# The folded chain of image 0 in a bank of its own, and image 2's statistics shared out anew, in a fused attention and convolution kernel

## The chip, the cores and the metric

The kernel runs on one core of one Trainium2 chip. The metric is the device time of one execution in microseconds, as the median of several executions; less is better. The profile is one separate execution.

## What is computed

For each of 8 images x (128 channels by 128x128 pixels) there are two layers, each with a group norm over 32 groups and a residual:

```python
# layer 0
n = gn(x); q, k, v = split(w_qkv @ n)            # 4 heads of 32 channels
k = softmax(k, axis=pixels)
context = k @ v.T                                 # 32x32 per head, over 16384 pixels
x1 = x + w_out @ (context.T @ q) + b_out
# layer 1
y = x1 + conv3x3(gn(x1), weight)
```

Since everything between x and x1 is linear in the pixels once the context is known, x1 is A x plus an offset for a 128x128 matrix A, and the 3x3 convolution of the normalised x1 is a 3x3 convolution of x with weights composed from A.

## The kernel before

An image is cut into 16 blocks of 1024 pixels; the blocks are numbered through (image 1 holds blocks 16 to 31). For a block, TensorE (PE) makes the keys (`key`), VectorE (DVE) takes their running maximum and copies them (`max`), ScalarE (ACT) the exponential (`exp`), PE turns it in two halves (`turn`), ACT moves each half out (`evict`), PE multiplies it with the turned pixels (`gram`), and DVE adds that to a sum (`add_gram`). Beside it PE makes the second moments of x from high and low parts (`split_high` on ACT, `split_low` on DVE, `cov` on PE for two blocks at a time, `add_cov` on DVE).

When an image's 16 blocks are done, its gram matrix is taken through a *chain* of nine small steps: PE makes step n (`chain`), DVE takes it up (`fold` n+1), and each waits for the other. The chain of image 0 runs in blocks 16, 17 and 18, three steps in each. Then in block 19 the weights of the convolution are composed (`compose`, `weights_high`, `weights_low`), and from there three convolution units per block (`unit`, nine products of 512 columns each) of image 0 run beside image 1's attention. Units, their inputs (`high`, `low`, `far`, `near`, ...) and outputs (`far_sums`, `near_sums`, `origin`, `edge`) follow the same pattern to the end of the kernel.

The order is written out by hand: `step_events(q)` gives one list of events for image q, every engine walks through the same list and does its own. An engine never passes an event of its own that waits. Waits are semaphore counts. Until block `FIRST_PARTED` (18) a key is a native float32 product; after it the operands are parted into high and low float32r numbers (`key_high` on ACT, `key_low` on DVE) and three products made.

PSUM is full: three banks for the units (`conv_ps`), two for keys and two for turned halves (`wide_ps`), and one, `gram_ps`, that the gram product, the moments, the chain's matrix (`mat_ps`) and the chain's vectors (`vec_ps`) share. So each of these waits until DVE has taken the last one out of the bank:

```python
if q and b < LAG:
    pe.wait_ge(*((chain_in, CHAIN * (q - 1) + 3), (chain_in, CHAIN * (q - 1) + 6), (var1_ready, q))[b])
```

The sums of x and of its squares that the group norm of image i needs (`stat`) are made one image ahead, 16 blocks of them; `load_stat` on the SyncE (SP) queue brings the block's pixels into one of two places of `x_pair`. Image 2's are shared: DVE takes the odd blocks, ACT the even ones. From image 3 on ACT has all.

Of the kernel before, what the change touches and what calls it, by code (L numbers as in the profile page):

```python
# [11 lines left out]
EPS = 1e-5  # L12
# [29 lines left out]
FIRST_PARTED = BLOCKS + 2  # L42
# [103 lines left out]

def stat_events(q, b):


    i, at = (q + 1, (b + 4,)) if b < 12 else (q + 2, (b - 12,))  # L150
    if q == 1 and b < 4:

        at = (2 * b,) if b < LAG else (2 * b, 2 * b + 1)
    return [event for j in at for event in (("stat", i, j), ("load_stat", BLOCKS * (i - 1) + j + 2))] if i < IMAGES else []


def first_step_events():
# [3 lines left out]
    for b in range(BLOCKS):  # L161
# [14 lines left out]
        for _ in range(FIRST_STATS[b]):  # L176
# [4 lines left out]
            ("load_turned", BLOCKS - 1 + TURNED), ("fold", 0, 0), ("pivot", 2)]  # L181
    return out


def step_events(q):
# [31 lines left out]
    for b in range(BLOCKS):  # L217
# [13 lines left out]
        if chained:  # L231
            chain(3 * b)
            out += [("stat", 2, 2 * b + 1), ("load_stat", BLOCKS + 2 * b + 3)] if q == 1 else []
# [8 lines left out]
        if composes:  # L242
            out.extend(compose_events(p, (3, 4, 5)))
        out += [("turn", s, 1), ("load", s + RING)]
# [29 lines left out]
def build(nc, x, x_turned, w_key, w_value, w_query, w_out, b_out, w_top, w_middle, w_bottom, identity, group_mean, head_mask, out):  # L274
# [3 lines left out]
    with ctx:  # L278
# [113 lines left out]
        mat_ps, cov_ps, vec_ps = gram_ps[:, 0:CH], gram_ps[:, 2 * CH:4 * CH], gram_ps[:, 192:192 + 32]  # L392
        MEANS, GROUP, VAR1, TAP_SUMS, MEAN, VAR = 0, 2, 3, 4, 13, 14
# [245 lines left out]
        def _(pe):  # L639
# [89 lines left out]
            def gram_product(s):  # L729
# [6 lines left out]
                if q and b < LAG:  # L736
                    pe.wait_ge(*((chain_in, CHAIN * (q - 1) + 3), (chain_in, CHAIN * (q - 1) + 6), (var1_ready, q))[b])
# [14 lines left out]
            def moment_product(q, n):  # L752
# [27 lines left out]
            def column(n, w, source):  # L780
                return pe.matmul(vec_ps[:, n:n + 1], w, source, start=True, stop=True)  # L781

            def chain(p, n):
                pe.wait_ge(chain_in, CHAIN * p + n + 1)
                if p == 0 and n == 1:
                    pe.wait_ge(chain_weights_loaded, 16 * 4)

                if p + 1 == IMAGES:

                    pe.wait_ge(cov_added, groups_until(IMAGES) - 1)  # L790
                elif n % 3 == 1:
# [3 lines left out]
                if n == 0:  # L795
                    last = pe.transpose(mat_ps, gram[:, 1:GRAM], ident[:, :])
                elif n == 1:
                    last = pe.matmul(mat_ps, wv_sb[:, :], chain_sb[:, :], start=True, stop=True)
                elif n == 2:
                    last = pe.matmul(mat_ps, chain_sb[:, :], wo_sb[:, :], start=True, stop=True)  # L800
                elif n == 3:
                    last = pe.matmul(mat_ps, wq_sb[:, :], chain_sb[:, :], start=True, stop=True)
                elif n == 4:
                    pe.transpose(mat_ps, a_full[:, :], ident[:, :])
                    last = pe.matmul(vec_ps[:, MEANS:MEANS + 2], a_full[:, :], means[:, p % 2, :], start=True, stop=True)
                elif n == 5:
                    last = column(GROUP, gmat[:, :], x1_means[:, :])
                elif n == 6:
                    pe.wait_ge(second_ready, p + 1)
                    last = pe.matmul(mat_ps, a_full[:, :], second[:, :], start=True, stop=True)  # L810
                elif n == 7:
                    last = column(VAR1, gmat[:, :], square_mean[:, :])
# [78 lines left out]
        def _(act):  # L891
# [44 lines left out]
            def statistics(i, j):  # L936

                n = BLOCKS * (i - 1) + j
                summed = n - BLOCKS + 1 - (BLOCKS // 2 if i > 2 else j // 2)
                if j == 0:  # L940
# [3 lines left out]
                               accum_out=x_sums[:, 0, j:j + 1]).then_inc(stat_summed, 1)  # L944
                act.wait_ge(stat_summed, summed)
                act.activation(x_pair[:, n % 2, :], x_pair[:, n % 2, :], ACT.Square,
                               accum_out=x_sums[:, 1, j:j + 1]).then_inc(stat_done[n % 2], 1)
# [36 lines left out]
            def step(q):  # L984
                for what, *at in step_events(q):
# [8 lines left out]
                    elif what == "stat":  # L994
                        if at[0] > 2 or at[0] == 2 and at[1] % 2 == 0:
# [25 lines left out]
        def _(dve):  # L1021
# [31 lines left out]
            def statistics(i, j):  # L1053

                dve.wait_ge(pair_loaded[j % 2], 16 * ((BLOCKS * (i - 1) + j) // 2 + 1))
                for h in range(2):
                    n = 2 * (j if i == 1 else j // 2) + h
# [9 lines left out]
            def shared_moments():  # L1067
# [4 lines left out]
                dve.reduce_sum(totals[:, :], x_sums[:, :, 0:BLOCKS:2], axis=mybir.AxisListType.X)  # L1072
# [112 lines left out]
            def fold(p, n):  # L1185
                now = p % 2
                mean, scale = means[:, now, 0:1], rstd[:, now:now + 1]
# [272 lines left out]
```

## Time and profile before

| | us |
|---|---|
| median of 3 executions | 1635.42 |
| lowest, highest | 1633.93, 1635.60 |
| the profiled execution | 1634.44 |
| its span on the core | 1632.6 |
| PE busy | 1589.8 (97%) |
| DVE busy | 1503.4 (92%) |
| ACT busy | 1139.7 (70%) |

The span goes from the first to the last instruction of the core. PE's busy time is modelled from pipelined matmuls, so 97% doesn't say that 97% of its peak is used; gaps in it are real.

### The profile page before, as it was taken

What the parts mean: (1) busy time and instruction counts of PE and PEld (TensorE: products, weight loads), DVE (VectorE), ACT (ScalarE), POOL (GpSimd) and SP (SyncE); (2) the same over time, 40 slices, a digit from 0 to 9 for tenths busy, and PEclk for the clock granted to TensorE, in tenths of its full rate; (3) what the DMA queues carried; (4) which work ended last, traced back from release to release, by engine and by line L of the source; (5) the groups of instructions that cost most, each with busy time, mean ns of one, the idle gap of its engine ahead of it and who ended that gap; (6) DMA issues with size and microseconds to landing.
All of it is one profiled execution on the core that took longest, in us unless ns stands there. A gap on an engine that the chain in (4) does not pass through costs nothing.

```text
span 1632.6 us, 25426 instructions
## 1 busy us (share of the span) xinstructions
PE 1589.8 (97%) x8860; PEld 1325.1 (81%) x8860; DVE 1503.4 (92%) x2230; ACT 1139.7 (70%) x1768; POOL 84.9 (5%) x92
## 2 busy tenths in 40 slices
PE   8887999999999999999999999999999999999998
PEld 7666888888888888888888888888888888888665
DVE  5767799998999999999999989999899999999997
ACT  3455777777888788877888778887787656664432
POOL 2000000100001000010000000010000100000000
PEclk9998999999999999999999999999999999999999
DMA  9976489777889779887888869887788866875686
GB/s 332 318 260 223 144 289 286 250 260 225 297 277 288 228 262 296 261 277 234 263 287 279 277 204 304 274 269 260 222 299 253 249 190 208 248 204 171 205 240 157
DMA packets 87148, 411.13 MB, mean 252 GB/s; under 512 B 9712, under 2 KB 14064, under 8 KB 62704
## 3 DMA queue, kind: packets, MB, share of 16 engines
q1 hardware_dynamic: 77376, 343.25, 58.4%
q0 software_dynamic: 9072, 66.06, 20.2%
q8 instruction: 74, 1.21, 0.3%
q14 instruction: 50, 0.41, 0.1%
q10 hardware_dynamic: 576, 0.20, 0.0%
HBM read 275.25 MB, written 133.17 MB: 250 GB/s over the span
## 4 chain that ended last, share of the span: by engine, by line
PE 77%; DVE 16%; issue 5%; DMA 1%; ACT 1%; DVEq 0%; ACTq 0%
PE conv_ps L641 13%; PE conv_ps L643 13%; PE conv_ps L642 13%; PE gram_ps L748 10%; PE gram_ps L776 6%; PE wide_ps L725 5%; PE wide_ps L641 3%; PE wide_ps L642 3%; PE conv_ps L696 3%; PE wide_ps L643 3%; DVE win_lo L1298 2%; DVE x_parts L1155 2%; PE gram_ps L781 1%; PE wide_ps L714 1%; DMA x_pair<-in_x 1%
## 5 line engine op out<-in xcount | busy, mean ns | idle before, releaser
L641 PE MATMUL conv_ps<-win_hi,wc_hi 128*128 128x512 f32 x1104 | 464.0, 420 | 0.0
L643 PE MATMUL conv_ps<-win_hi,wc_lo 128*128 128x512 f32 x1104 | 440.2, 399 | 0.0
L642 PE MATMUL conv_ps<-win_lo,wc_hi 128*128 128x512 f32 x1104 | 440.1, 399 | 0.0
L921 ACT ACTIVATE et<-wide_ps 128x512 f32<-128x512 f32 x256 | 152.0, 594 | 195.3 <-PE wide_ps L725 194.8
L748 PEld LDWEIGHTS gram_ps<-xt,et 128*128 128x128 f32 x2048 | 248.3, 192 | 15.0 <-issue 4.2
L748 PE MATMUL gram_ps<-xt,et 128*128 128x129 f32 x2048 | 251.8, 275 | 2.6 <-issue 1.6
L643 PEld LDWEIGHTS conv_ps<-win_hi,wc_lo 128*128 128x128 f32 x1104 | 207.8, 188 | 52.5
L642 PEld LDWEIGHTS conv_ps<-win_lo,wc_hi 128*128 128x128 f32 x1104 | 208.9, 189 | 41.6 <-issue 1.9
L641 PEld LDWEIGHTS conv_ps<-win_hi,wc_hi 128*128 128x128 f32 x1104 | 208.2, 189 | 42.3 <-issue 1.9
L953 ACT ACTIVATE win_hi<-points 128x1024 fp32r<-128x1024 f32 x184 | 195.1, 1060 | 60.3 <-DVE points L1293 46.0
L1298 DVE TENSOR_TENSOR win_lo<-points,win_hi 128x1024 fp32r<-128x1024 f32 x184 | 224.3, 1219 | 3.7 <-ACT win_hi L953 3.7
L1139 DVE TENSOR_SCALAR_CACHE_REDUCE e_block<-wide_ps,neg_max 128x1024 f32<-128x1024 f32 x128 | 163.6, 1278 | 12.4 <-PE wide_ps L714 12.4
L909 ACT ACTIVATE e_block<-wide_ps,neg_max 128x1024 f32<-128x1024 f32 x128 | 142.9, 1117 | 45.1 <-DVE e_block L1139 44.6
L934 ACT ACTIVATE key_hi<-x_ring 128x1024 fp32r<-128x1024 f32 x110 | 116.6, 1060 | 60.6 <-PE wide_ps L643 59.5
L725 PE MATMUL wide_ps<-ident,e_block 128*128 128x128 f32 x1024 | 156.1, 275 | 2.6 <-ACT e_block L909 2.6
L725 PEld LDWEIGHTS wide_ps<-ident,e_block 128*128 128x128 f32 x1024 | 126.8, 143 | 35.3 <-issue 10.3
L1155 DVE TENSOR_TENSOR x_parts<-xt,x_parts 128x1024 fp32r<-128x1024 f32 x118 | 143.8, 1219 | 12.5 <-ACT x_parts L928 12.5
L1161 DVE TENSOR_TENSOR key_lo<-x_ring,key_hi 128x1024 fp32r<-128x1024 f32 x110 | 134.0, 1218 | 0.0
L928 ACT ACTIVATE x_parts<-xt 128x1024 fp32r<-128x1024 f32 x118 | 124.7, 1057 | 4.3 <-PE gram_ps L776 4.3
L776 PEld LDWEIGHTS gram_ps<-x_parts 128*128 128x128 f32 x928 | 118.3, 189 | 10.7 <-issue 4.3
L776 PE MATMUL gram_ps<-x_parts 128*128 128x256 f32 x928 | 121.8, 284 | 3.0 <-DVE square_mean L1222 1.2
L1420 POOL DMA_DIRECT2D out<-stage x63 | 55.2, 876 | 1243.4 <-DVE stage L1336 1231.3
(191 smaller groups left out, 2309.3 us busy)
## 6 DMA issues: line engine op xcount, KB each, us to landing
xt<-in_x_turned SPq DMA_DIRECT2D x128, 516.0 KB, 3.8
x_ring<-in_x SPq DMA_DIRECT2D x128, 512.0 KB, 7.9
out<-far_sum SPq DMA_DIRECT2D x63, 1024.0 KB, 6.2
out<-stage POOLq DMA_DIRECT2D x63, 1024.0 KB, 11.8
x_pair<-in_x SPq DMA_DIRECT2D x114, 512.0 KB, 7.4
x_tile<-in_x SPq DMA_DIRECT2D x48, 1152.0 KB, 5.5
x_tile<-in_x SPq DMA_DIRECT2D x16, 1088.0 KB, 5.1
x_tile<-in_x SPq DMA_DIRECT2D x4, 512.0 KB, 12.0
```

The lines of the kernel that those rows point to most:

```text
L641: pe.matmul(ps_out, w_hi, m_hi, start=start, stop=False)
L642: pe.matmul(ps_out, w_hi, m_lo, start=False, stop=False)
L643: return pe.matmul(ps_out, w_lo, m_hi, start=False, stop=stop)
L725: last = pe.transpose(et_banks[h][:, i * 128:(i + 1) * 128], e_block[:, s % 2, h * HALF + i * 128:h * HALF + (i + 1) * 128], ident[:, :])
L748: last = pe.matmul(gram_ps[:, 0:GRAM], et[:, s % 2, h, i, :], xt[:, s % TURNED, SUB * h + i, :], start=(h == 0 and i == 0), stop=(h == 1 a ...
L776: last = pe.matmul(moments_ps, x_parts[:, s % 2, i, 0, :], x_parts[:, s % 2, i, :, :].rearrange("n k c -> n (k c)"), start=start, stop=stop)
L909: act.activation(e_block[:, s % 2, :], key_ps, ACT.Exp, bias=neg_max[:, b % 4:b % 4 + 1], scale=-1.0).then_inc(exp_ready, 1)
L921: act.activation(et[:, s % 2, h, :, :], et_banks[h].rearrange("n (s c) -> n s c", c=CH), ACT.Identity).then_inc(et_ready, 1)
L953: act.activation(inner(pair_of(win_hi, pair)), pair_of(points, pair), ACT.Identity).then_inc(win_hi_ready, 1)
L1139: dve.tensor_scalar(e_block[:, s % 2, :], key_ps, 1.0, neg_max[:, before:before + 1], ALU.mult, ALU.min, accum_out=neg_max[:, b % 4:b % 4 ...
L1155: dve.tensor_tensor(x_parts[:, s % 2, :, 1, :], xt[:, s % TURNED, :, 1:GRAM], x_parts[:, s % 2, :, 0, :].bitcast(f32), ALU.subtract).then_ ...
L1298: dve.tensor_tensor(inner(pair_of(win_lo, pair)), pair_of(points, pair), inner(pair_of(win_hi, pair)).bitcast(f32), ALU.subtract).then_inc ...
```

## The change

In image 1's first three blocks, while no unit uses them, the chain of image 0 gets bank 2 of `conv_ps` for steps 0 to 7; their waits for the gram bank, and the gram and moment products' waits for the chain, go. The events of these blocks are written in a new list, in which both halves of a block are turned first, the key of the next block comes after the moments, and `add_cov` and `max` come after the second fold. Step 8, nine products of one column, moves from block 18 to block 19, behind the composing. The first parted key moves from block 18 to block 21, so three keys become native products and three `key_high` and `key_low` go. DVE takes image 2's statistics of blocks 0, 1, 2, 5, 8, 11, 14 and 15, ACT the other eight, none of them in blocks 16 to 18.

```diff
-FIRST_PARTED = BLOCKS + 2
+FIRST_PARTED = BLOCKS + 5
...
+SHARED_ODD = (0, 1, 2, 5, 8, 11, 14, 15)
+SHARED_EVEN = (3, 4, 6, 7, 9, 10, 12, 13)
+SECOND_STATS = ((0,), (1,), (2,), (3,), (4, 5), (6,), (7, 8), (9,), (10, 11), (12,), (13, 14), (15,))
...
-    if q == 1 and b < 4:
-
-        at = (2 * b,) if b < LAG else (2 * b, 2 * b + 1)
+    if q == 1 and b < 12:
+        at = SECOND_STATS[b]
...
+    for b in range(LAG):
+        s = BLOCKS + b
+        out += [("turn", s, 0), ("evict", s, 0), ("turn", s, 1), ("evict", s, 1)]
+        chain(3 * b)
+        moments = moment_events(1, b)
+        out += [("cov", *at) for at in moments]
+        out += [("key", s + 1), ("load", s + RING)]
+        out += stat_events(1, b)
+        chain(3 * b + 1)
+        out += [("add_cov", *at) for at in moments] + ([("second", 0)] if b == 0 else [])
+        out += [("max", s + 1), ("gram", s), ("add_gram", s), ("exp", s + 1), ("split_high", s)]
+        if b < LAG - 1:
+            chain(3 * b + 2)
+        else:
+            out.append(("root", 0))
+        out += [("split_low", s), ("load_turned", s + TURNED)]
+        out += FIRST_TILE.get((1, b), [])
...
             out.extend(compose_events(p, (3, 4, 5)))
+            if q == 1:
+                chain(CHAIN - 1)
...
+        first_mat_ps, first_vec_ps = conv_ps[:, 2, 0:CH], conv_ps[:, 2, 192:192 + 32]
...
-                if q and b < LAG:
+                if q > 1 and b < LAG:
...
+                elif q == 0 and follower == BLOCKS or q == 1 and follower <= LAG:
+
+                    pass
...
+                mat, vec = (first_mat_ps, first_vec_ps) if p == 0 and n < CHAIN - 1 else (mat_ps, vec_ps)
```

How the order moves. PE, from the key ahead of the chain through block 16, before (L796, L798, L800 are chain steps 0, 1, 2; L776 the moments; L714 and L641 to L643 keys; L725 turned halves; L748 gram):

```order
L725 MATMUL wide_ps<-ident,e_block 128x128 x4
L714 MATMUL wide_ps<-x_ring,wk_now 128x512 x2
L796 MATMUL gram_ps<-ident,gram 128x128
L776 MATMUL gram_ps<-x_parts 128x256 x16
L725 MATMUL wide_ps<-ident,e_block 128x128 x4
L798 MATMUL gram_ps<-native_win,wv_sb 128x128
L748 MATMUL gram_ps<-xt,et 128x129 x8
L800 MATMUL gram_ps<-wo_sb,native_win 128x128
L725 MATMUL wide_ps<-ident,e_block 128x128 x4
```

And in the change, where the same things have L841, L843, L845, L817, L752, L763 and L786:

```order
L763 MATMUL wide_ps<-ident,e_block 128x128 x8
L841 MATMUL conv_ps<-ident,gram 128x128
L817 MATMUL gram_ps<-x_parts 128x256 x16
L752 MATMUL wide_ps<-x_ring,wk_now 128x512 x2
L843 MATMUL conv_ps<-native_win,wv_sb 128x128
L786 MATMUL gram_ps<-xt,et 128x129 x8
L845 MATMUL conv_ps<-wo_sb,native_win 128x128
L763 MATMUL wide_ps<-ident,e_block 128x128 x8
```

The key of block 17 stood ahead of chain step 0; it now stands behind the moments and ahead of step 1, and both turned halves stand ahead of step 0.

DVE in the same block, before (L1197 and L1199 are folds 1 and 2, L1177 `add_cov`, L1139 `max`, L1161 `key_low`, L1146 `add_gram`, L1155 `split_low`):

```order
L1197 TENSOR_SCALAR native_win<-gram_ps,means,rstd 128x128
L1058 BN_STATS x_stats<-x_pair 128x6 x2
L1177 TENSOR_TENSOR cov<-cov,gram_ps 128x256
L1182 SCALAR_TENSOR_TENSOR native_win<-cov 128x128
L1199 TENSOR_TENSOR native_win<-gram_ps,mask 128x128
L1139 TENSOR_SCALAR e_block,neg_max<-wide_ps,neg_max 128x1024
L1161 TENSOR_TENSOR key_lo<-x_ring,key_hi 128x1024
L1146 COPY gram<-gram_ps 128x129
```

And in the change:

```order
L1244 TENSOR_SCALAR native_win<-conv_ps,means,rstd 128x128
L1104 BN_STATS x_stats<-x_pair 128x6 x2
L1246 TENSOR_TENSOR native_win<-conv_ps,mask 128x128
L1223 TENSOR_TENSOR cov<-cov,gram_ps 128x256
L1228 SCALAR_TENSOR_TENSOR native_win<-cov 128x128
L1185 TENSOR_SCALAR e_block,neg_max<-wide_ps,neg_max 128x1024
L1192 COPY gram<-gram_ps 128x129
L1248 COPY native_win<-conv_ps 128x128
```

`add_cov` now stands behind fold 2, so behind the key on PE; `key_low` is gone, and fold 3 (L1248) stands ahead of `split_low`.

DVE at the end of block 26, before (L1298 `low`, L1293 `ends`, L1336 `edge`):

```order
L1155 TENSOR_TENSOR x_parts<-xt,x_parts 128x8x128
L1326 TENSOR_TENSOR stage<-stage,conv_ps 128x4x128
L1298 TENSOR_TENSOR win_lo<-points,win_hi 128x8x128
L1293 SCALAR_TENSOR_TENSOR points<-diffs 128x1024
L1336 TENSOR_TENSOR stage<-stage,conv_ps 128x4x128
L1250 TENSOR_TENSOR diffs<-x_tile 128x1024
```

And in the change:

```order
L1201 TENSOR_TENSOR x_parts<-xt,x_parts 128x8x128
L1373 TENSOR_TENSOR stage<-stage,conv_ps 128x4x128
L1345 TENSOR_TENSOR win_lo<-points,win_hi 128x8x128
L1340 SCALAR_TENSOR_TENSOR points<-diffs 128x1024
L1104 BN_STATS x_stats<-x_pair 128x6 x2
L1383 TENSOR_TENSOR stage<-stage,conv_ps 128x4x128
L1297 TENSOR_TENSOR diffs<-x_tile 128x1024
```

A pair of statistics instructions (L1104) stands there now. The one at the end of block 27 is in both kernels; before, those of blocks 21, 23 and 25 stood where the change has those of 20, 22 and 24, and block 19 had one more.

## Rows read from the trace of the kernel before

**Rows 1.** Page: span, busy time by engine.

```profile
span 1632.6 us, 25426 instructions
...
PE 1589.8 (97%) x8860; PEld 1325.1 (81%) x8860; DVE 1503.4 (92%) x2230; ACT 1139.7 (70%) x1768; POOL 84.9 (5%) x92
```

**Rows 2.** Window of 20 us; busy us of each engine, granted clock, DMA share, GB/s.

```profile
140.00:160.00 20.00, 14.26 (x71) 12.33 (x71) 12.39 (x27) 13.51 (x21) 0.00 (x0) 0.74 0.58 185
```

**Rows 3.** Timeline of PE, blocks 16 to 19: start us, us, instruction, [idle before <- released by].

```profile
130.81 0.60 PE L725 MATMUL wide_ps<-ident,e_block 128*128 128x128 f32 x4
...
134.28 2.14 PE L776 MATMUL gram_ps<-x_parts 128*128 128x256 f32 x16 [0.97 <-DVE native_win L1197]
...
138.09 2.02 PE L748 MATMUL gram_ps<-xt,et 128*128 128x129 f32 x16 [0.60 <-ACT et L921]
...
146.19 0.48 PE L804 MATMUL gram_ps<-ident,native_win 128*128 128x128 f32 x1 [2.40 <-DVE native_win L1203]
...
148.05 3.78 PE L748 MATMUL gram_ps<-xt,et 128*128 128x129 f32 x16 [1.17 <-issue]
...
157.68 2.15 PE L776 MATMUL gram_ps<-x_parts 128*128 128x256 f32 x16 [1.16 <-DVE square_mean L1222]
...
164.89 0.58 PE L781 MATMUL gram_ps<-offset_dev,base 128*128 128x1 f32 x4 [1.66 <-DVE gram L1150]
...
176.44 0.47 PE L641 MATMUL conv_ps<-win_hi,wc_hi 128*128 128x512 f32 x1
```

**Rows 4.** Timeline of DVE, same blocks.

```profile
132.63 0.29 DVE L1195 TENSOR_SCALAR gram<-gram,denom_inv 128x128 f32<-128x128 f32 x1
...
144.65 1.23 DVE L1298 TENSOR_TENSOR win_lo<-points,win_hi 128x1024 fp32r<-128x1024 f32 x1 [1.83 <-ACT win_hi L953]
...
146.05 1.28 DVE L1058 BATCH_NORM_STATS2 x_stats<-x_pair 128x6 f32<-128x512 f32 x2
...
147.75 1.28 DVE L1139 TENSOR_SCALAR_CACHE_REDUCE e_block<-wide_ps,neg_max 128x1024 f32<-128x1024 f32 x1
...
152.14 1.22 DVE L1155 TENSOR_TENSOR x_parts<-xt,x_parts 128x1024 fp32r<-128x1024 f32 x1
...
163.74 0.75 DVE L1241 SCALAR_TENSOR_TENSOR wc_made<-tap_ident,std,base 128x512 f32<-128x512 f32 x1
```

**Rows 5.** Timeline of ACT, same blocks.

```profile
143.57 1.04 ACT L953 ACTIVATE win_hi<-points 128x1024 fp32r<-128x1024 f32 x1
...
149.07 1.11 ACT L909 ACTIVATE e_block<-wide_ps,neg_max 128x1024 f32<-128x1024 f32 x1 [2.54 <-DVE e_block L1139]
```

**Rows 6.** Timeline of PE: a native key product; the last composed units.

```profile
124.37 1.88 PE L714 MATMUL wide_ps<-x_ring,wk_now 128*128 128x512 f32 x4
...
174.66 1.46 PE L661 MATMUL conv_ps<-base,a_dev 128*128 128x384 f32 x4
```

**Rows 7.** Windows of 4 us.

```profile
144.00:148.00 4.00, 0.70 (x3) 0.61 (x3) 3.32 (x9) 2.53 (x4) 0.00 (x0) 0.72 0.67 247
148.00:152.00 4.00, 3.78 (x16) 3.51 (x16) 2.30 (x4) 2.93 (x4) 0.00 (x0) 0.50 0.80 262
164.00:168.00 4.00, 3.11 (x21) 3.14 (x22) 2.17 (x6) 3.73 (x6) 0.00 (x0) 0.78 0.20 47
```

**Rows 8.** Timeline of DVE, blocks 23 to 28.

```profile
230.43 0.34 DVE L1150 SCALAR_TENSOR_TENSOR gram<-gram,alpha,gram_ps 128x129 f32<-128x129 f32 x1
...
253.36 0.35 DVE L1150 SCALAR_TENSOR_TENSOR gram<-gram,alpha,gram_ps 128x129 f32<-128x129 f32 x1
...
280.02 1.29 DVE L1058 BATCH_NORM_STATS2 x_stats<-x_pair 128x6 f32<-128x512 f32 x2
```

**Rows 9.** Timeline of ACT, block 24.

```profile
237.47 0.60 ACT L921 ACTIVATE et<-wide_ps 128x512 f32<-128x512 f32 x1 [1.61 <-PE wide_ps L725]
```

**Rows 10.** Timeline of PE, block 29.

```profile
291.55 0.47 PE L641 MATMUL wide_ps<-key_hi,wk_hi 128*128 128x512 f32 x1 [1.69 <-DVE key_lo L1161]
```

**Rows 11.** Window in image 2, block 35.

```profile
367.00:370.00 3.00, 3.00 (x14) 2.59 (x13) 2.93 (x7) 1.25 (x4) 0.90 (x1) 0.60 0.40 140
```

More of the change, by code:

```diff
@@ L181, in first_step_events, with second_step_blocks, chain @@
             ("load_turned", BLOCKS - 1 + TURNED), ("fold", 0, 0), ("pivot", 2)]
+    return out
+def second_step_blocks():
+    out = []
+    def chain(n):
+        out.extend([("chain", 0, n), ("fold", 0, n + 1)])
+    for b in range(LAG):
[15 more added lines that the diff above has]
+        out += FIRST_TILE.get((1, b), [])
     return out
@@ L216, in step_events @@
         return first_step_events()
-    for b in range(BLOCKS):
+    if q == 1:
+        out += second_step_blocks()
+    for b in range(LAG if q == 1 else 0, BLOCKS):
         s = BLOCKS * q + b
@@ L232, in step_events @@
             chain(3 * b)
-            out += [("stat", 2, 2 * b + 1), ("load_stat", BLOCKS + 2 * b + 3)] if q == 1 else []
         if q + 1 < IMAGES:
@@ L790, in chain @@
                     pe.wait_ge(cov_added, groups_until(IMAGES) - 1)
+                elif p == 0 and n < CHAIN - 1:
+                    pass
                 elif n % 3 == 1:
@@ L938, in statistics @@
                 n = BLOCKS * (i - 1) + j
-                summed = n - BLOCKS + 1 - (BLOCKS // 2 if i > 2 else j // 2)
-                if j == 0:
+                column = j if i > 2 else SHARED_EVEN.index(j)
+                summed = BLOCKS * (i - 2) + j + 1 - BLOCKS // 2 if i > 2 else column + 1
+                if column == 0:
                     act.wait_ge(pivot_ready, i - 1)
@@ L994, in step @@
                     elif what == "stat":
-                        if at[0] > 2 or at[0] == 2 and at[1] % 2 == 0:
+                        if at[0] > 2 or at[0] == 2 and at[1] in SHARED_EVEN:
                             statistics(*at)
@@ L1056, in statistics @@
                 for h in range(2):
-                    n = 2 * (j if i == 1 else j // 2) + h
+                    n = 2 * (j if i == 1 else SHARED_ODD.index(j)) + h
                     ins = dve.bn_stats(x_stats[:, 6 * n:6 * n + 6], x_pair[:, j % 2, h * HALF:(h + 1) * HALF])
@@ L1186, in fold @@
                 now = p % 2
+                mat, vec = (first_mat_ps, first_vec_ps) if p == 0 and n < CHAIN else (mat_ps, vec_ps)
                 mean, scale = means[:, now, 0:1], rstd[:, now:now + 1]
@@ L1217, in fold @@
                 elif n == 7:
-                    then(form_ready, p + 1, dve.scalar_tensor_tensor(out=form[:, :], in0=mat_ps, scalar=1.0 / PIXELS,
+                    then(form_ready, p + 1, dve.scalar_tensor_tensor(out=form[:, :], in0=mat, scalar=1.0 / PIXELS,
                                                                      in1=a_rows[:, :], op0=ALU.mult, op1=ALU.mult))
@@ L1361, in step @@
                     elif what == "stat":
-                        if at[0] == 1 or at[0] == 2 and at[1] % 2:
+                        if at[0] == 1 or at[0] == 2 and at[1] in SHARED_ODD:
                             statistics(*at)
```

45 lines of the change are left out of this document (23 added, 22 removed).

## The prediction

> **What bounds the kernel now.** I read the page first, to see which engine fills the span: PE is busy for 97% of it and DVE for 92% [rows 1], so a stage is worth its gain on whichever of the two ends last there. Then the windows of 20 us, to find where they are not full. Nearly everywhere after 180 us PE has 19.6 to 20 of 20 us; the exception is the first part of image 1, where PE has 14.26 us of the 20 from 140 on, DVE 12.39, and PE's granted clock is 0.74 [rows 2]. That is where the change works. Then the timeline of each engine over blocks 16 to 19, to see what every gap waits for. From the turned half of block 16 at 130.81 to the first unit at 176.44 there are 45.6 us [rows 3]. The gaps there are the chain's: the moments wait 0.97 us for fold 1, since they share its bank; chain step 4 waits 2.40 us for fold 4, which itself stands behind a `win_lo` on DVE that waited 1.83 us for ACT [rows 3, 4]; the gram product of block 17 waits 1.17 us for fold 5; the moments at 157.68 wait 1.16 us for fold 7; the nine columns of step 8 wait 1.66 us [rows 3]. The thin stretches also cost clock: the mean granted clock is 0.72 in 144 to 148, 0.50 in 148 to 152 and 0.78 in 164 to 168 (1.0 is 2.4 GHz, 0.50 is 1.2 GHz) [rows 7], and a gram product takes 3.78 us there against 2.02 us [rows 3].
>
> **Blocks 16 to 19 in the new order.** I lay the events out from the end of fold 0, which doesn't move: 132.92 [rows 4]. Durations are those of the rows at full clock; a small fold or chain step takes 0.15 to 0.6 us in the same stretch, and I give each its share.
>
> Block 16. Chain step 0 (0.3) and the moments (2.14 [rows 3]), which no longer wait, end at 135.4. The key is native and takes 1.88 [rows 6], to 137.3. Step 1 (0.5) ends at 137.8, fold 2 (0.3) at 138.1, and only then DVE takes `add_cov` (0.4), for which the gram product waits: 138.5. That product started at 138.09 before [rows 3]. So nothing is won here: the wait for the bank has become a wait for a fold behind a key. `second`, then `max` (1.28 [rows 4]) end at 140.1, `exp` (1.11 [rows 5]) at 141.3, and the turned halves of block 17 start.
>
> Block 17. ACT has `split_high` and `high` (1.04 each [rows 5]), to 143.4; DVE's `low` (1.23) ends at 144.8, fold 4 at 145.15, a pair of statistics (1.28 [rows 4]) at 146.4, fold 5 at 147.0, `max` at 148.3, `exp` at 149.45. PE has steps 3 and 4 and a native key beside this and starts the gram product at 145.9; before, 148.05 [rows 3]. ACT's gain is the statistics it no longer has and `key_high`, DVE's is `key_low` (each over 1 us a block).
>
> Block 18. `high` on ACT ends at 151.8, and `split_low` (1.22 [rows 4]) at 152.0, which the moments wait for. Moments 2.15, key 1.88, step 7, folds 8 and `add_cov` (0.5) bring the gram product to 157.1, with 2.02 its end to 159.1. `add_gram` (0.35), then the scaled weights, whose last part takes 0.75 [rows 4] and all 1.2, to 160.7.
>
> Block 19. Six composed units: two took 1.46 [rows 6], and those of two products are a little shorter, so 6 x 0.7 = 4.2; the key 1.9; then the columns: 4 of 18 took 0.58 [rows 3] with their overlap, so between 18 x 0.11 = 2.0 and 18 x 0.145 = 2.6 us, I take 2.2 as they start without a wait; one turned half 0.5. The first unit starts at 160.7 + 4.2 + 1.9 + 2.2 + 0.5 = 169.5, against 176.44: **6.9 us earlier**. Nothing else is late there: DVE's `low` ends at 163.2, ahead of the first copies of the weights' low part. On the SP queue the ring load now stands ahead of the statistics' load, and `load_turned` behind fold 3; each lands blocks before its use.
>
> The price of the native keys is in these sums. Their cover is thin: PE has some 80% of the stretch.
>
> **The statistics.** From block 20 on DVE runs without a gap: its `add_gram` of blocks 23 and 25 start at 230.43 and 253.36 [rows 8], 22.93 us for two blocks, and what it does between them adds up to that. A pair of statistics costs it 1.29 less 0.1 of overlap, 1.2 us [rows 8]. The change moves three of them one block ahead, which leaves every sum of two blocks the same, but it takes the one out of block 19, where DVE still has slack, and puts one at the end of block 26, where it has none. So DVE reaches block 28 1.2 us later against PE. PE already waits there, 1.69 us for DVE's `key_low` before the key of block 30 [rows 10], so the 1.2 is paid whole. Lower bound 0, if DVE had slack in 27; it shows none. ACT's three more, about 2.4 us each, go into blocks 21, 23 and 25, ahead of an ACT that idles 1.61 us before a turned half in the next block and about 1 us before the half ahead of it [rows 9]: hidden; without that cover it would be 2.4 less 1.6, 0.8 us a time.
>
> **The clock.** The sum above takes full clock throughout. Before, it fell twice here. In the new order PE is still thin twice: from 148.3 to 152.0 it has only two turned halves and a chain step, some 1.4 us; and the columns of step 8 now stand right ahead of the units. In image 2 the clock fell behind such columns with PE otherwise full: 0.60 over 367 to 370 [rows 11]. And the wait in block 28 grows from 1.7 to 2.9 us. The price of one fall is that of a gram product in one: 3.78 - 2.02 = 1.8 us [rows 3]. From none (0) to three (5.4), I take one, 1.8, since the thin places are shorter than the 2.4 us of gap followed by 1.17 that brought the first fall.
>
> **Sum.** 6.9 - 1.2 - 1.8 = 3.9 us. On the profiled execution's own 1634.44 that is 1630.5. That execution lies 1.0 under the median, 1635.42, and on the median's scale it is **1631.5**.
>
> **Rivals.**
>
> No fall of the clock: 6.9 - 1.2 = 5.7 us, 1629.7. For it: no wait over 1.5 us is left on PE in blocks 16 to 19. Against it: rows 11, where there was no long wait either. 28%.
>
> PE and DVE in step. With a pair of statistics at the end of an even block, DVE is 1.2 us later through the odd one, where PE waits for `key_low` of the block after next; I read 0.8 us of slack there, so 0.4 us of wait. I take it as absorbed, as PE waits for `add_cov` one block later anyway. If it isn't, and ACT's extra 0.8 comes out too, four pairs of blocks pay 0.4 to 1.2 each, 3 us more: 0.9 us of gain, 1634.5. 14%.
>
> The change doesn't do what it says: the chain leaves the bank, but each fold still waits behind DVE's long copies and PE's longer keys, as block 16 shows, so blocks 17 and 18 also end where they did, and what is left is the higher clock, twice 1.8, less the statistics' 1.2 and some: about 2 us, 1633.4. Against it: DVE loses three `key_low` and ACT as many `key_high` and three statistics in these blocks. 10%.
>
> The other side: the clock falls at 148 and doesn't come back before the units. Then block 18 and 19 run at half of it: moments +2, key +1.9, gram +1.8, a second key +1.9, composing +3, columns and turned halves +2, about 12 us less the 2 that wait on DVE anyway: 10. 5.7 - 10 = -4.3, slower, 1639.7. It decides from 5.7 us of such cost, some 11 us of PE's work at the low clock. For it: the fall at 145.8 lasted about 10 us, since a thin order doesn't raise the clock again. Against it: the moments and the key behind it are 4 us without a gap. 6%. The Trainium skill (TensorE: Matmul & The Clock Gate, Part 1) holds that the low clock is the default state and that activity releases it, which speaks for this rival; the trace agrees that thin work at 0.50 stays there from 148 to 152.
>
> **How the numbers follow.** The forecast with one fall has 42%, the others 28, 14, 10 and 6. A measurement of this kernel can tell about 0.2%, 3.3 us. One fall, at 3.9, lies just over that; with 1 us either way for the hand-laid order I give it three in four of being over: 0.32. With nearly all of no fall, 0.28, and a little of the others: faster 0.62. Slower 0.06. The same: 0.32. The range reaches from no fall and unpaid statistics, 6.9 + 0.7 us of gain, 1627.8, to the rival in step, 1634.5, with 0.3 for the scatter of the runs: 1634.8. It leaves out the slow rival and the far ends, some 15 in 100.
>
> **What the profile after would show.** The gram product of block 16 starts at 138.3 to 138.8 and that of block 17 at about 146; the first unit at 169 to 170. Clock 1.00 from 132 to 148; if it shows 0.5 for more than 4 us before the units, the clock term was too small. `add_gram` of blocks 23 to 25 still 22.9 apart. PE's wait before the key of block 30 at 2.7 to 3.0 us; if it stays at 1.7 the statistics' term was wrong. From block 31 on everything is the same, only earlier. What would make it wrong: a chain step that DVE reaches late, since three events in a row wait on each fold.

## The result, and the profile after

The change makes the kernel faster than forecast: 1625.87 us (median of 6 runs, 1624.31 to 1628.49) against 1634.08 for the kernel before (6 runs, 1631.92 to 1635.60). The ratio is 0.9949 with an interval of 0.9939 to 0.996, a gain of 8.2 us. The forecast was 1631.5 with a range from 1627.8, so the result lies below the range. The profiled execution took 1626.03 us, 8.4 less than the one before.

The head of the page shows the span 8.4 us shorter, and PE still at 97% of it [rows 1]:

```profile
span 1624.2 us, 25396 instructions
...
PE 1582.5 (97%) x8854; PEld 1317.6 (81%) x8854; DVE 1499.2 (92%) x2227; ACT 1135.7 (70%) x1765; POOL 84.7 (5%) x92
```

The same windows as [rows 2] and [rows 7] (busy us of PE, weight loads, DVE, ACT, POOL, then the granted clock):

```profile
140.00:160.00 20.00, 15.49 (x105) 12.27 (x104) 15.21 (x36) 10.92 (x16) 0.55 (x1) 1.00 0.59 212
144.00:148.00 4.00, 3.25 (x21) 2.18 (x20) 3.97 (x10) 1.35 (x3) 0.00 (x0) 1.00 0.51 164
148.00:152.00 4.00, 2.41 (x23) 2.32 (x22) 2.14 (x7) 2.98 (x4) 0.00 (x0) 1.00 0.60 235
164.00:168.00 4.00, 4.00 (x31) 3.44 (x30) 1.78 (x6) 2.20 (x4) 0.00 (x0) 1.00 0.27 111
```

The clock is 1.00 in all of them, where it was 0.72, 0.50 and 0.78. PE got through 105 records from 140 to 160 instead of 71. No part of blocks 16 to 31 shows a lower clock.

PE through blocks 16 to 19, which answers to [rows 3] (start, us, instruction, idle before and its releaser):

```profile
134.66 0.33 PE L841 MATMUL conv_ps<-ident,gram 128*128 128x128 f32 x1 [1.14 <-DVE gram L1242]
134.76 2.15 PE L817 MATMUL gram_ps<-x_parts 128*128 128x256 f32 x16
136.75 1.88 PE L752 MATMUL wide_ps<-x_ring,wk_now 128*128 128x512 f32 x4
138.47 0.38 PE L843 MATMUL conv_ps<-native_win,wv_sb 128*128 128x128 f32 x2
139.61 2.02 PE L786 MATMUL gram_ps<-xt,et 128*128 128x129 f32 x16 [0.76 <-issue]
...
142.36 1.09 PE L763 MATMUL wide_ps<-ident,e_block 128*128 128x128 f32 x8 [0.51 <-ACT e_block L954]
...
146.14 0.33 PE L849 MATMUL conv_ps<-ident,native_win 128*128 128x128 f32 x1 [0.75 <-DVE native_win L1250]
...
146.45 2.03 PE L786 MATMUL gram_ps<-xt,et 128*128 128x129 f32 x16
...
150.19 1.09 PE L763 MATMUL wide_ps<-ident,e_block 128*128 128x128 f32 x8 [1.59 <-ACT e_block L954]
...
151.26 2.54 PE L817 MATMUL gram_ps<-x_parts 128*128 128x256 f32 x16
153.64 1.88 PE L752 MATMUL wide_ps<-x_ring,wk_now 128*128 128x512 f32 x4
...
156.27 2.02 PE L786 MATMUL gram_ps<-xt,et 128*128 128x129 f32 x16 [0.63 <-issue]
...
159.85 0.70 PE L696 MATMUL conv_ps<-base,a_dev 128*128 128x256 f32 x2 [0.63 <-DVE wc_made L1288]
...
165.58 0.50 PE L822 MATMUL gram_ps<-offset_dev,base 128*128 128x1 f32 x4
...
167.90 0.48 PE L679 MATMUL conv_ps<-win_hi,wc_hi 128*128 128x512 f32 x1
```

The waits of the chain, the gram products and the moments for each other's place in the bank are gone. Chain step 4 (L849) still waits for fold 4, 0.75 us instead of 2.40 [rows 3], and the turned halves and the composing wait for ACT's `exp` and for DVE's last part of the weights. One wait for the bank is left: the gram products of blocks 16 and 18 wait 0.76 and 0.63 us. The profile names no releaser ("issue"), but the code lets them wait for `add_cov`, which ends 0.10 us ahead of each (139.10 + 0.41 and 155.75 + 0.41 in DVE's rows below). This execution came to block 16 later by 1.7 us (fold 0 ends at 134.61, not 132.92), from image 0, where no instruction is changed. So places are compared from the end of fold 0. To the first unit it is 167.90 - 134.61 = 33.3 us, against 43.5 before [rows 3, 4].

| stretch | before, us | after, us | difference | forecast |
|---|---|---|---|---|
| to the end of fold 0 | 132.9 | 134.6 | +1.7 | 0 |
| fold 0 to the first unit | 43.5 | 33.3 | -10.2 | -6.9, and +1.8 for the clock |
| `add_gram` of block 19 to that of 28 | 108.6 | 109.75 | +1.2 | +1.2 |
| `add_gram` of 32 to that of 127 | 1147.4 | 1146.3 | -1.1 | 0 |

The rest of the span differs by under 0.3 us. The last row isn't the change: the composing in images 2 to 7 is the same code in both kernels, and the clock falls there in five of the six images before and in four of the six after. With and without such a fall this stage differs by 0.9 us. The first row and the last are of the size by which runs of one kernel scatter.

DVE, which answers to [rows 4] and [rows 8]:

```profile
138.89 0.29 DVE L1246 TENSOR_TENSOR native_win<-conv_ps,mask 128x128 f32<-128x128 f32 x1 [1.98 <-PE conv_ps L843]
139.10 0.41 DVE L1223 TENSOR_TENSOR cov<-cov,gram_ps 128x256 f32<-128x256 f32 x1
...
143.47 1.22 DVE L1201 TENSOR_TENSOR x_parts<-xt,x_parts 128x1024 fp32r<-128x1024 f32 x1 [1.28 <-ACT x_parts L973]
144.61 1.22 DVE L1345 TENSOR_TENSOR win_lo<-points,win_hi 128x1024 fp32r<-128x1024 f32 x1
...
151.30 1.23 DVE L1201 TENSOR_TENSOR x_parts<-xt,x_parts 128x1024 fp32r<-128x1024 f32 x1 [1.86 <-ACT x_parts L973]
...
155.75 0.41 DVE L1215 COPY cov<-gram_ps 128x256 f32<-128x256 f32 x1
...
223.07 0.35 DVE L1196 SCALAR_TENSOR_TENSOR gram<-gram,alpha,gram_ps 128x129 f32<-128x129 f32 x1
234.13 0.35 DVE L1196 SCALAR_TENSOR_TENSOR gram<-gram,alpha,gram_ps 128x129 f32<-128x129 f32 x1
246.00 0.35 DVE L1196 SCALAR_TENSOR_TENSOR gram<-gram,alpha,gram_ps 128x129 f32<-128x129 f32 x1
...
261.33 1.29 DVE L1104 BATCH_NORM_STATS2 x_stats<-x_pair 128x6 f32<-128x512 f32 x2
...
277.38 0.42 DVE L1223 TENSOR_TENSOR cov<-cov,gram_ps 128x256 f32<-128x256 f32 x1
```

In block 16 DVE waits 1.98 us for chain step 1, which stands behind the key: there the wait for the bank has become a wait for a key, as foreseen, and `add_gram` of block 16 is 7.06 us behind fold 0 (7.22 before). `add_gram` of blocks 23 and 25 are still 246.00 - 223.07 = 22.93 us apart. The pair that now stands at the end of block 26 is the one at 261.33. PE in block 22, at block 28 and at the key of block 30, which answers to [rows 10]:

```profile
200.37 0.47 PE L679 MATMUL wide_ps<-key_hi,wk_hi 128*128 128x512 f32 x1 [0.84 <-DVE key_lo L1207]
...
277.91 2.02 PE L786 MATMUL gram_ps<-xt,et 128*128 128x129 f32 x16 [0.53 <-issue]
...
284.19 0.47 PE L679 MATMUL wide_ps<-key_hi,wk_hi 128*128 128x512 f32 x1 [1.68 <-DVE key_lo L1207]
```

### The profile page after: what moved, and what is told of

Its sections match the earlier page's. It is cut to its first block, busy times and chain, and to the rows that moved or that the text cites. A ratio compares the mean times of both kernels' runs of the same rounds, so it can differ in the third digit from the quotient of the medians.

```text
span 1624.2 us, 25396 instructions
## 1 busy us (share of the span) xinstructions
PE 1582.5 (97%) x8854; PEld 1317.6 (81%) x8854; DVE 1499.2 (92%) x2227; ACT 1135.7 (70%) x1765; POOL 84.7 (5%) x92
## 4 chain that ended last, share of the span: by engine, by line
PE 77%; DVE 16%; issue 5%; DMA 1%; ACT 1%; DVEq 0%; ACTq 0%
PE conv_ps L679 13%; PE conv_ps L681 13%; PE conv_ps L680 13%; PE gram_ps L786 10%; PE gram_ps L817 6%; PE wide_ps L763 5%; PE conv_ps L734 3%; PE wide_ps L679 2%; PE wide_ps L681 2%; PE wide_ps L680 2%; DVE win_lo L1345 2%; DVE x_parts L1201 2%; PE wide_ps L752 2%; PE gram_ps L822 1%; PE conv_ps L909 1%
## 5 line engine op out<-in xcount | busy, mean ns | idle before, releaser
L786 PEld LDWEIGHTS gram_ps<-xt,et 128*128 128x128 f32 x2048 | 246.9, 191 | 13.6 <-issue 2.5
L786 PE MATMUL gram_ps<-xt,et 128*128 128x129 f32 x2048 | 249.8, 274 | 1.9 <-issue 1.9
L763 PE MATMUL wide_ps<-ident,e_block 128*128 128x128 f32 x1024 | 154.4, 274 | 5.0 <-ACT e_block L954 5.0
L763 PEld LDWEIGHTS wide_ps<-ident,e_block 128*128 128x128 f32 x1024 | 125.5, 142 | 37.8 <-issue 10.1
L1207 DVE TENSOR_TENSOR key_lo<-x_ring,key_hi 128x1024 fp32r<-128x1024 f32 x107 | 130.2, 1217 | 0.0
L817 PEld LDWEIGHTS gram_ps<-x_parts 128*128 128x128 f32 x928 | 118.4, 189 | 8.5 <-issue 1.8
L817 PE MATMUL gram_ps<-x_parts 128*128 128x256 f32 x928 | 122.0, 284 | 1.0 <-DVE x_parts L1201 0.7
## 6 DMA issues: line engine op xcount, KB each, us to landing
out<-stage POOLq DMA_DIRECT2D x63, 1024.0 KB, 11.8
```

Source lines behind the costliest of these rows:

```text
L763: last = pe.transpose(et_banks[h][:, i * 128:(i + 1) * 128], e_block[:, s % 2, h * HALF + i * 128:h * HALF + (i + 1) * 128], ident[:, :])
L786: last = pe.matmul(gram_ps[:, 0:GRAM], et[:, s % 2, h, i, :], xt[:, s % TURNED, SUB * h + i, :], start=(h == 0 and i == 0), stop=(h == 1 a ...
L817: last = pe.matmul(moments_ps, x_parts[:, s % 2, i, 0, :], x_parts[:, s % 2, i, :, :].rearrange("n k c -> n (k c)"), start=start, stop=stop)
```

## The experiments

"The stretch" is from the end of fold 0 to the first unit: 43.52 us before, 33.29 after. "The image" is from `add_gram` of block 19 to that of 28: 108.60 before, 109.75 after. Both are read from each kernel's profiled execution, so they are free of the scatter elsewhere. Each is one execution. Where the clock doesn't fall the stretch repeats well: it is 33.29 us in the change, and 33.28 and 33.29 in the two kernels below that differ from it in the statistics alone. A fall of the clock moves it by microseconds. The theory of the prediction is that the bank's waits and their order set the stretch; its rivals are that the clock does it, or that DVE's and ACT's lighter load (native keys, statistics) does.

**The bank alone.** The kernel before, with steps 0 to 7 in the bank of their own; its order, keys and statistics stay.

```diff
-                    last = pe.transpose(mat_ps, gram[:, 1:GRAM], ident[:, :])
+                    last = pe.transpose(mat, gram[:, 1:GRAM], ident[:, :])
...
-                if q and b < LAG:
+                if q > 1 and b < LAG:
                     pe.wait_ge(*((chain_in, CHAIN * (q - 1) + 3), ...
```

> The kernel before with one part of the change alone: steps 0 to 7 of image 0's chain have bank 2 of conv_ps, and the gram and moment products of blocks 16 to 18 no longer wait for the chain. Order, keys and statistics as before. The stretch from the end of fold 0 to the first unit took 43.5 us before and 33.3 in the change. Theory A (the waits for the bank are the gain): it falls to 37 or less. Theory B (what counts is that PE has no thin stretch, so that its clock stays up; the waits alone are some 3 us): 39 to 42, with the clock still at 0.5 in part of it. Theory C (the new order is the gain, and the bank only permits it): 42 to 44.

Measured: 1630.73 us, ratio 0.997 [0.9957, 0.9982]; the stretch 37.52, the image 108.57. So 6.0 us come with the bank in the old order, between the 37 or less of the first theory and the 39 to 42 of the second. Up to `add_gram` of block 16 the clock is 1.00 in both kernels, and that comes 5.67 us behind fold 0 instead of 7.22: 1.55 us of waiting alone. The clock's part in the rest, in the windows:

```profile
144.00:148.00 4.00, 2.93 (x17) 2.93 (x18) 3.97 (x11) 1.45 (x3) 0.00 (x0) 0.73 0.66 215
148.00:152.00 4.00, 3.36 (x19) 2.67 (x18) 2.74 (x6) 3.97 (x6) 0.00 (x0) 0.85 0.61 231
152.00:156.00 4.00, 2.94 (x24) 2.61 (x23) 2.44 (x5) 3.38 (x6) 0.00 (x0) 1.00 0.70 260
...
160.00:164.00 4.00, 3.05 (x23) 3.08 (x24) 2.64 (x8) 3.79 (x6) 0.00 (x0) 0.86 0.42 137
164.00:168.00 4.00, 4.00 (x18) 3.41 (x18) 2.57 (x5) 1.74 (x4) 0.00 (x0) 0.71 0.92 346
```

It still falls twice, but comes back at 149, not at 156 as before.

**Filler, nothing else.** The kernel before, with products into a free bank ahead of four waits of PE. They compute nothing that is used. `FILLED` is {4: 3, 8: 2}.

```diff
+                    if what == "chain" and at[0] == 0:
+                        filler(FILLED.get(at[1], 0))
+                    if what == "cov" and tuple(at) == (1, 0):
+                        filler(1)
+                    if what == "gram" and at[0] == 17:
+                        filler(1)
```

> The kernel before, with filler products added on PE where it waits: three ahead of chain step 4, one ahead of the gram product of block 17, one ahead of the moments of blocks 16 and 17, two ahead of step 8 (float32, 384 columns, about 0.7 us each, into a bank nobody reads, so they add work and compute nothing). No wait is taken away. Theory B: the granted clock stays at 1.00 through 140 to 176 us, the gram product of block 17 takes 2.0 us instead of 3.8, and the stretch from fold 0 to the first unit shrinks from 43.5 to 37 to 40. Theory A: the clock is a side effect, and the stretch stays within 1 us of 43.5 or grows.

Measured: 1633.72 us, ratio 0.9989 [0.998, 0.9999]; the stretch 41.42.

```profile
148.00:152.00 4.00, 2.82 (x19) 2.06 (x19) 3.83 (x10) 1.53 (x3) 0.00 (x0) 1.00 0.58 194
...
160.00:164.00 4.00, 3.59 (x17) 3.41 (x17) 2.40 (x5) 1.15 (x2) 0.55 (x1) 0.50 0.79 262
164.00:168.00 4.00, 4.00 (x20) 3.31 (x18) 3.12 (x7) 3.97 (x8) 0.00 (x0) 0.68 0.00 0
```

The filler kept the clock through block 17, where `add_gram` came 1.8 us earlier, and it fell at 160 instead. With every wait in its place the higher clock gave 2.1 us in this execution, and a fall of 6.8 us was still left. Neither forecast held, the 37 to 40 of the clock theory nor a stretch within 1 us of 43.5: the clock is a part and not the whole.

**The statistics as before.** The changed kernel with the old shares of image 2.

```diff
-SHARED_ODD = (0, 1, 2, 5, 8, 11, 14, 15)
+SHARED_ODD = (1, 3, 5, 7, 9, 11, 13, 15)
```

> The change, with the statistics of image 2 shared as before: ACT the even blocks, DVE the odd, a pair of each in blocks 16, 17, 18 and 19. If the 1.2 us that the change gives back by block 28 come from the new places, add_gram of block 28 comes 1.2 us nearer to that of block 19 than in the change. If ACT's statistics were on the path in blocks 16 to 18, the stretch from fold 0 to the first unit grows from 33.3 by 2 to 5 us; if ACT's idle time hides them, by less than 1 us.

Measured: 1625.11 us, ratio 0.9939 [0.9925, 0.9954]; the stretch 33.28, the image 108.59. In the new order ACT's statistics are hidden in blocks 16 to 18, and the new shares only cost their 1.2 us.

**Parted keys.** The changed kernel with `FIRST_PARTED = BLOCKS + 2`, and `key_high` and `key_low` back in blocks 16 to 18.

> The change, with the keys of blocks 18, 19 and 20 parted as before (three float32r products instead of a native one, key_high on ACT and key_low on DVE again). PE saves about 0.3 us a key, DVE gets three copies of 1.2 us more. If DVE and ACT set blocks 17 and 18, the stretch from fold 0 to the first unit grows from 33.3 to 35 to 37; if PE does, it shrinks by up to 1 us.

Measured: 1628.37 us, ratio 0.9954 [0.9938, 0.997]; the stretch 33.94, the image 109.76. The native keys give 0.65 us, where the stretch was expected to grow to 35 to 37: over a microsecond less per block on DVE and ACT, nearly all of it off the path. Its profiled execution is 2.1 us above the change's; the other part lies where nothing was changed, 0.5 us ahead of fold 0 and 0.9 in images 2 to 7.

**Step 8 where it was.** The changed kernel with the columns at the end of block 18, ahead of composing.

> The change, with step 8 of the chain back at the end of block 18, ahead of the composing. The nine columns cost PE 2.1 us wherever they stand. If moving them behind the composing gained something (they and fold 9 off the way of the composed weights), the stretch from fold 0 to the first unit grows from 33.3 by 1 to 2 us; if PE is simply busy, it stays within 0.5 us. If thin columns lower the clock where they stand, the granted clock shows 0.5 behind them.

One run, 1629.97 us; the stretch 35.54, 2.25 longer. PE:

```profile
159.67 0.61 PE L822 MATMUL gram_ps<-offset_dev,base 128*128 128x1 f32 x4 [1.56 <-DVE wc_made L1288]
...
162.82 0.98 PE L696 MATMUL conv_ps<-base,a_dev 128*128 128x256 f32 x2
...
165.31 2.38 PE L752 MATMUL wide_ps<-x_ring,wk_now 128*128 128x512 f32 x4
```

The columns wait 1.56 us for the last weights, where composing waits 0.63 in the change; and behind them the clock fell, so a pair of composing products took 0.98 instead of 0.60 and the key 2.38 instead of 1.88. Of the 2.25 some 0.9 is the wait and the rest, 1.3, is mostly the clock.

**The moments late.** The changed kernel, with one wait moved: the first moments of image 1 wait for `split_low` of block 17 ahead of their first product, not ahead of their ninth.

```diff
+                if q == 1 and n == 0:
+                    pe.wait_ge(part_low_ready, splits(BLOCKS + 1))
                 for b in group:
                     s = BLOCKS * q + b
                     pe.wait_ge(part_low_ready, splits(s))
```

> The change, with the moments of blocks 16 and 17 waiting for split_low of block 17 before their first product, not before the ninth. The prediction reckoned so. If that was a cause of the mis-sized sum, the key of block 19 starts 0.8 to 1.3 us later against fold 0 (19.0 us in the change, 21.2 in the prediction's layout) and the first unit as much; if something else hid it, under 0.3.

One run, 1629.05 us; the stretch 37.01, 3.7 longer.

```profile
151.45 3.75 PE L819 MATMUL gram_ps<-x_parts 128*128 128x256 f32 x16 [1.27 <-DVE x_parts L1203]
155.00 2.92 PE L752 MATMUL wide_ps<-x_ring,wk_now 128*128 128x512 f32 x4
```

A wait of 1.27 us, and the moments take 3.75 and the key 2.92: the clock fell at 150. Expected were 0.8 to 1.3 us.

**The same wait, filled.** As that kernel, with one filler product (unused) ahead of the wait.

> e6 with one filler product (0.7 us, into a bank nobody reads) ahead of the moments' wait, so that the clock has less reason to fall; it adds nothing while PE waits anyway. e6 was 3.7 us longer than the change, with the clock at 0.5 for 6.8 us. If the clock stays at 1.00 now, what is left is the wait itself: the key of block 19 starts 20.0 to 20.4 us after fold 0 (19.0 in the change, 21.7 in e6), the stretch is 34.3 to 34.8. If it is over 36 with the clock full, the wait cost more than that.

One run, 1626.03 us; the stretch 34.25.

```profile
150.25 0.81 PE L813 MATMUL conv_ps<-base,ident 128*128 128x384 f32 x2
151.48 2.18 PE L820 MATMUL gram_ps<-x_parts 128*128 128x256 f32 x16 [0.43 <-DVE x_parts L1204]
```

Now the clock stays at 1.00 and the wait costs 34.25 - 33.29 = 0.96 us. The other 2.8 us of the 3.7 were the clock. That the one product of 0.8 us decided it isn't shown: there is one execution of each kernel, and in the composing of images 2 to 7 the clock falls in some images and not in others with the same instructions.

**Statistics moved otherwise.** The changed kernel with DVE taking the pairs 0, 1, 2, 3, 6, 9, 12 and 15, which keeps three of them early and the later ones evenly spread.

> The change, with DVE's statistics of image 2 at the end of blocks 16 to 19, 21, 23, 25 and 27 (blocks 0, 1, 2, 3, 6, 9, 12, 15 of the image), ACT's one in each of 19 to 26. If the price of the new sharing is the pair that stands at the end of block 26, where DVE is full, instead of 19, where it isn't, the distance from add_gram of block 19 to that of block 28 falls from 109.75 to 108.6 us, and the kernel is 1.2 us faster than the change. If ACT's load is the cause, it stays.

Measured: 1630.02 us, ratio 0.9971 [0.9959, 0.9983]; the stretch 33.29 and the image 112.06, 2.3 us worse than the change where 1.2 better was expected. The waits of ACT name the cause (us in total, times, longest). The first row is this kernel's, the second the change's:

```profile
ACT x_pair L989 <- DMA x_pair<-in_x: 12.5, 3, 5.0
...
ACT x_pair L989 <- DMA x_pair<-in_x: 0.5, 1, 0.5
```

ACT's pairs had come a block forward, ahead of the end of their load, and DVE then waited for ACT's next copies (0.64 us for `split_high` at 262.67). How far ahead the loads run bounds the sharing too, not only which engine has time.

**The key first in block 16.** As the last kernel, and the key of block 17 ahead of chain step 0, while DVE is still at fold 0.

```diff
+        out += [("key", s + 1)] if b == 0 else []
         chain(3 * b)
...
-        out += [("key", s + 1), ("load", s + RING)]
+        out += [("key", s + 1)] if b else []
+        out += [("load", s + RING)]
```

> e7 and one thing more: in block 16 the key of block 17 goes ahead of chain step 0, into the 1.14 us in which PE waits for fold 0 in the change. Then step 1 isn't behind the key: fold 2 comes 1.2 to 1.7 us earlier, and with it add_cov, the gram product of block 16 and all behind them. Expected: fold 0 to first unit 31.6 to 32.3 us instead of 33.3. If DVE's own order sets block 16, no gain. Together with e7's 1.2 this should beat the change by 2 to 3 us.

Measured: 1628.81 us, ratio 0.9958 [0.9946, 0.9971]; the stretch 31.94, 1.35 shorter, since step 1 no longer stands behind the key. The image, 115.34, again pays for the statistics, and for a fall of the clock at 258, so this kernel doesn't beat the change by the expected 2 to 3 us.

**The sharing alone.** The kernel before with the new shares only.

> The kernel before with the new sharing of image 2's statistics alone. In the change the sharing gains nothing in blocks 16 to 19 (e3). If ACT's statistics mattered in the old order, where chain step 4 waits 2.40 us for a DVE copy that waits for ACT, the stretch from fold 0 to the first unit falls from 43.5 by 2 to 5 us, some of it clock; if not, it stays within 0.5 us. From add_gram of block 19 to that of 28: 109.75, 1.2 us more than before, in either case.

Measured: 1632.96 us, ratio 0.9988 [0.9978, 0.9999]; the stretch 40.25, the image 109.78. In the old order the sharing did help, by 3.3 us: `split_high` and `high` no longer stood behind a statistics pair on ACT, and the gram product of block 17 ran at full clock, 1.8 us shorter than in the low one. The fall came later, at the moments behind a wait of 2.81 us:

```profile
148.81 2.02 PE L751 MATMUL gram_ps<-xt,et 128*128 128x129 f32 x16 [0.87 <-issue]
...
156.89 3.16 PE L779 MATMUL gram_ps<-x_parts 128*128 128x256 f32 x16 [2.81 <-DVE square_mean L1226]
```

**Bank and sharing, old order.**

> e1 and e10 together: the kernel before with the bank and the new sharing, in the old order and with parted keys. e1 took 37.5 us from fold 0 to the first unit, with two short falls of the clock in them, the change 33.3. If the written-out order is worth nothing beside the bank and ACT's relief, 33 to 34; if it is worth 2 us or more, 35 to 37.

Measured: 1629.66 us, ratio 0.997 [0.9959, 0.9981]; the stretch 36.19, the image 111.44. So 43.5 (before), 37.5 (bank), 36.2 (with the sharing), 33.3 (with the order, the native keys and step 8 moved). `add_gram` of block 18 is only 0.4 us later than in the change; the other 2.5 us come behind it, where step 8 stands ahead of the composing and waits, and the clock is low:

```profile
156.00:160.00 4.00, 1.93 (x15) 1.77 (x15) 3.78 (x9) 3.19 (x4) 0.00 (x0) 0.92 0.32 119
160.00:164.00 4.00, 4.00 (x18) 3.82 (x19) 1.52 (x7) 0.00 (x0) 0.00 (x0) 0.50 0.44 132
...
158.83 0.58 PE L787 MATMUL gram_ps<-offset_dev,base 128*128 128x1 f32 x4 [2.07 <-DVE gram L1161]
```

That is mostly the place of step 8, which cost 2.25 us in the changed kernel too, and hardly the new order of blocks 16 to 18. The expectation took 35 to 37 as the sign of an order worth 2 us or more; against the change with step 8 back (35.54) only 0.65 us are left for the order and the native keys together, which is what the native keys measured. Beside the bank and the new sharing, then, the order of blocks 16 to 18 isn't shown to be worth anything by itself. What it does is to make the sharing needless: with the old shares the stretch is 37.52 in the old order and 33.28 in the new, 4.2 us apart, of which step 8 and the native keys explain 2.9.

**A version that takes what was learned.** The change with the statistics as before and the key first in block 16.

> The change with two edits: the statistics of image 2 shared as before (e3: the same stretch of 33.3 us, and 108.6 us from add_gram of block 19 to that of 28 instead of 109.75), and the key of block 17 ahead of chain step 0 (e8: a stretch of 31.9). If the two are independent: stretch 31.9 to 32.0 and 108.6, the kernel 2.5 us faster than the change, about 1.4 us faster than e3. If ACT's statistics in blocks 16 to 18 come onto the path once the key is out of the way: a stretch of 32.5 to 34.

Measured: 1625.08 us (6 runs, 1622.02 to 1626.76), ratio 0.9939 [0.9925, 0.9953]; the stretch 32.16, the image 108.59, so 2.3 us less than the change in the two stages. Its profiled execution is the shortest of all, `span 1620.2 us`, but it is also the fastest of its six, with two falls of the clock in images 2 to 7 where the change's has four. Against the change its median is 0.8 us less, which these runs don't tell from nothing, and against the change with the old shares (1625.11), where 1.4 were expected, it is the same.

The new order without the bank wasn't tried: there `add_cov` stands behind fold 2, fold 2 waits for step 1, and in the shared bank step 1 would wait for `add_cov`, so the three would wait for each other for ever.

## Why the prediction was wrong, point by point

**Block 16: right.** "Nothing is won here" held. The gram product starts 5.0 us behind fold 0, laid out at 5.6 and 5.2 before.

**Blocks 16 to 19, the sum of 6.9 us: this step failed.** It was 10.2. The events came in the forecast order and waited for what was named, so the mechanism stood, but the durations of the layout were too long, and ever more so:

| from the end of fold 0, us | laid out | measured |
|---|---|---|
| gram product of block 16 | 5.6 | 5.0 |
| gram product of 17 | 13.0 | 11.8 |
| key of 19 | 21.2 | 19.0 |
| gram product of 18 | 24.2 | 21.7 |
| first unit | 36.6 | 33.3 |

Two things explain most of it. First, the moments were made to wait whole for `split_low` of block 17. They cover blocks 16 and 17, and only the ninth product on needs 17: they started at 151.26, beside that `split_low` (151.30), and took 2.54. The filled wait measured this: 0.96 us of the 3.3. Second, I added busy times, but what stands next on an engine starts before the last one's shown end. The moments show 2.15 us and the key follows 1.99 behind their start; the key shows 1.88 and step 1 follows 1.72 behind. On DVE `win_lo` shows 1.22 and starts 1.14 behind `x_parts`. From the first composed product to the first unit it took 167.90 - 159.85 = 8.05 us where I laid out 8.8. Some 0.1 us for each of about two dozen instructions on the path would make the remaining 2.3; that is worked out from these pairs of rows, and no run tested it by itself.

**The clock, 1.8 us: failed too, in the same direction.** None of the falls came, so the rival without a fall (28%) is what happened, though a wait over 1.5 us was left: PE waited 1.59 us for `exp` before the turned halves at 150.19. The thin place at 148 was rightly seen (PE is busy for 2.41 of 4 us), and the price of a fall rightly of that size: 2.8 us with the moments late, where it lasted 6.8 us, and 1.3 with step 8 back, where it lasted 3.4. But I took the thin places as likely to bring one. Of the nine profiled kernels with the new order seven, the change among them, hold 1.00 from fold 0 to the first unit, and the other two have step 8 back or the moments late; all five in the old order show a fall. How near the clock is to its fall, the pair with the late moments suggests, one execution each: 0.50 for 6.8 us without a product of 0.8 us, 1.00 with it. For the slow rival I took 148 to 152 as thin work at 0.50. That reading was wrong: PE is busy for 3.78 of the 4 us there [rows 7]. The Trainium skill (TensorE: Matmul & The Clock Gate, Part 1) has the low clock as the state that activity releases. The traces agree in part: in the kernel with filler the clock is 1.00 from 148 to 152, where it was 0.50, but [rows 11] shows a mean of 0.60 where PE has 3.00 of 3 us. With the rival without a fall and the sum as it was, the time would still have been 1629.7. Only both misses together leave the range.

**The statistics, 1.2 us: right in size, wrong in place.** The image is 1.15 us longer, and with the old shares it is not. But PE's wait before the key of block 30 stayed at 1.68 us. From DVE's pair at the end of block 26 (261.33) on DVE has no gap, so its `add_cov` (277.38) came 1.2 us later against the blocks before, and PE's gram product of block 28, which waits for it, got a wait of 0.53 us that it didn't have. The other part is a wait of 0.84 us for `key_low` at 200.37, behind the pair that now stands in block 20; neither wait is there with the old shares. From `add_gram` of block 19 to that of 28 PE's waits sum to 1.36 us; before, they were this one of 0.41:

```profile
216.47 2.02 PE L748 MATMUL gram_ps<-xt,et 128*128 128x129 f32 x16 [0.41 <-issue]
```

The wait of 0.84 us is the one that the rival in step had named; it came once and not in each pair of blocks. By the key of block 30 PE was already set back by as much as DVE. The price was paid earlier than where I looked for it. That DVE and PE stay in step through blocks 20 to 27 held: `add_gram` of the odd blocks is 1.2 us late against the even ones, and it comes back each time.

**The bank and the rest: undersold.** The rival by which the waits would only move to DVE is refuted by the bank alone, which gives 6.0 us, 1.55 of them ahead of any fall of the clock. Native keys and ACT's three statistics, which I named as the gain of blocks 17 and 18, give 0.65 and nothing in the new order. The place of step 8, which I didn't price by itself, is worth 2.25 us, some of it clock. What the runs show of the 10.2 us is the bank first, then step 8.

**The sum.** Forecast 6.9 - 1.2 - 1.8 = 3.9. Measured 10.2 - 1.2 + 1.1 (images 2 to 7) - 1.7 (image 0) = 8.4, on the profiled executions. The range was built from the rivals' conditions and held no error of the layout itself, though the layout was a sum of some thirty durations, all taken long.

How the 10.2 us part between waits and clock stays open. The filler gives 2.1 us for a part of the clock's share in the old order. The kernels without the change's order all still have a fall, so beyond block 16 none shows the waits alone.

## What to carry to other kernels

Lay a new order out from start to start of neighbouring instructions in the trace, not from their busy times, and let an instruction group wait only as deep into it as it really must; a sum of thirty durations needs an error of its own in the range. Where a stretch is thin, find out whether the clock is near its fall with one filler product before and one wait more, and in several executions: here a wait worth 0.96 us came with 2.8 us more from the low clock. Measure the parts of a combined change one by one, and backwards from the change too: here the bank and the later step 8 earned nearly all of it, the native keys 0.65 us, and the new sharing, useful in the old order, cost 1.2 us in the new one.

## What the runs showed of the hardware

PE's granted clock fell to 0.50 around a wait of 1.27 us, and not where a single product stood ahead of the same wait (one execution each). It also fell in stretches that the trace shows as busy: behind the 18 one-column products of step 8 with composing right behind them (at 162.9 with step 8 back), though in the change the same products at 165.58, with units behind them, brought no fall. Whether such a place brings one differs between images of one execution: four of six after, five of six before. And filler that kept the clock in block 17 was followed by a fall in block 18, at 159.8: it moved the fall and did not remove it.
